# Last ternary layer of a transformer kernel split by token halves into two PSUM banks, its bias ahead of the deviation, and the layer normalisation issued as a three-operand VectorE instruction

### What is the reference?

```python
def _layernorm(x): (x - mean(x)) / sqrt(var(x) + 1e-5)

x = x + 0.5 * ffn0(_layernorm(x))     # layer A
x = x + attn0(_layernorm(x))          # layer B
x = x + 0.5 * ffn0(_layernorm(x))     # layer C
x = x + 0.5 * ternary(_layernorm(x))  # layer D: y = LN(x) @ w_eff.T + bias
x = x + attn1(_layernorm(x))          # layer E, 16 heads of 64
x = x + 0.5 * ternary(_layernorm(x))  # layer F, the last
```

### What was edited?

The last sequence's last layer is done by token halves: half 0 is transposed into bank 3 and half 1 into bank 7, each as soon as its own half of x is added; ScalarE copies each half by itself, TensorE projects each by itself and back into the same bank, and each half of the update waits for its own projection alone. In VectorE's list the bias addition of that sequence stands ahead of the reciprocal (the step "deviation"). And every normalisation of layers A, B, C and E (32 instructions) is now a scalar_tensor_tensor, whose second factor is the 1/deviation column repeated along the row, in place of a tensor_scalar with two per-partition scalars.

```diff
@@ ORDER, dve @@
-    b3.finish b3.deviation b3.bias b3.update
+    b3.finish b3.bias b3.deviation b3.update
@@ -536,8 +536,9 @@
         def ln_normalise(dve, q, s):
             dve.wait_ge(q["rstd"], s + 1)
             for j in range(J):
-                dve.tensor_scalar(xn[:, s, j, :], x[:, s, j, :], moments[:, s, j, 0:1], rstd[:, s, j:j + 1],
-                                  ALU.subtract, ALU.mult).then_inc(q["xn_ready"], 1)
+                dve.scalar_tensor_tensor(out=xn[:, s, j, :], in0=x[:, s, j, :], scalar=moments[:, s, j, 0:1],
+                                         in1=rstd[:, s, j:j + 1].to_broadcast([P, C]), op0=ALU.subtract,
+                                         op1=ALU.mult).then_inc(q["xn_ready"], 1)
 
         def add_bias(pool, q, s, row):
 
@@ -756,17 +757,18 @@
 
         def tern_bias_dve(dve, q, s):
 
-            dve.wait_ge(q["t_ready"], s + 1)
+            dve.wait_ge(q["t_ready"], s + 1 + (J - 1 if s == NB - 1 else 0))
             dve.wait_ge(q["moments"], J * (s + 1))
             dve.tensor_tensor(x[:, s], x[:, s], btern_b[:, :].unsqueeze(1).to_broadcast([P, J, C]),
                               ALU.add).then_inc(q["bias_added"], 1)
 
-        def tern_update(dve, q, s, y):
-            dve.wait_ge(q["y_ready"], s + 1)
+        def tern_update(dve, q, s, y, halved=False):
             dve.wait_ge(q["rstd"], s + 1)
             dve.wait_ge(q["bias_added"], s + 1)
             for j in range(J):
-                dve.scalar_tensor_tensor(out=x[:, s, j, :], in0=y[:, j, :], scalar=rstd[:, s, j:j + 1],
+                if halved or j == 0:
+                    dve.wait_ge(q["y_ready"], s + 1 + j)
+                dve.scalar_tensor_tensor(out=x[:, s, j, :], in0=y(j), scalar=rstd[:, s, j:j + 1],
                                          in1=x[:, s, j, :], op0=ALU.mult, op1=ALU.add).then_inc(q["updated"], 1)
 
         def tern_layer(at, q, before):
@@ -795,7 +797,7 @@
                 elif step == "moments":
                     ln_moments(eng, q, s)
                 elif step == "update":
-                    tern_update(eng, q, s, two(bank_b(s, at)))
+                    tern_update(eng, q, s, lambda j: two(bank_b(s, at))[:, j, :])
 
             def pool(eng, step, s):
                 if step == "deviation":
@@ -874,6 +876,9 @@
 
         def out_bank(t, j):
             return halves(MISC if t.m < EARLY_QUADS else Q_BANK if t.last and j else LATE_BANK)
+
+        def end_half(j):
+            return banks[LATE_BANK if j else MISC][:, 0:P]
 
         def tile_rows(g):
             return slice(g * Q4, (g + 1) * Q4)
@@ -1046,16 +1051,24 @@
 
                     for _ in range(KEEP_WARM):
                         eng.transpose(banks[S_BANK[0]][:, 0:P], ident[:, :], ident[:, :])
-                eng.wait_ge(q["x_added"], QUADS * (b + 1) + (J - 1 if b == NB - 1 else 0))
-                turn_x(eng, b, halves(MISC)).then_inc(t_f["t_ready"], 1)
+                if b < NB - 1:
+                    eng.wait_ge(q["x_added"], QUADS * (b + 1))
+                    turn_x(eng, b, halves(MISC)).then_inc(t_f["t_ready"], 1)
+                else:
+                    for j in range(J):
+                        eng.wait_ge(q["x_added"], QUADS * (b + 1) + j)
+                        eng.transpose(end_half(j), x[:, b, j, :], ident[:, :]).then_inc(t_f["t_ready"], 1)
 
             def tern_project(b):
                 wait_misc_drained(eng, f"b{b}.project")
                 eng.wait_ge(t_f["xT_ready"], b + 1)
                 for j in range(J):
-                    mm = eng.matmul(halves(MISC)[:, j, :], xT[:, b, 1 + j * P:1 + (j + 1) * P], wT[:, TW, :],
-                                    start=True, stop=True)
-                mm.then_inc(t_f["y_ready"], 1)
+                    if b == NB - 1:
+                        eng.wait_ge(t_f["xT_ready"], b + 1 + j)
+                    mm = eng.matmul(end_half(j) if b == NB - 1 else halves(MISC)[:, j, :],
+                                    xT[:, b, 1 + j * P:1 + (j + 1) * P], wT[:, TW, :], start=True, stop=True)
+                    if b == NB - 1 or j == J - 1:
+                        mm.then_inc(t_f["y_ready"], 1)
 
             def pair(step, t):
                 if step in ("max0", "max1"):
@@ -1132,9 +1145,13 @@
                         eng.wait_ge(q["pv_ready"], 2 * ((b - 1) * QUADS + (part // J + 1) * (QUADS // G)))
                     eng.copy(v1[:, j, heads, :], banks[MISC][:, :].rearrange("p (h c) -> p h c", c=D)
                              ).then_inc(q["v_copied"], 1)
-                elif step == "turned":
+                elif step == "turned" and b < NB - 1:
                     eng.wait_ge(t_f["t_ready"], b + 1)
                     eng.copy(xT[:, b, 1:1 + S], banks[MISC][:, 0:S]).then_inc(t_f["xT_ready"], 1)
+                elif step == "turned":
+                    for j in range(J):
+                        eng.wait_ge(t_f["t_ready"], b + 1 + j)
+                        eng.copy(xT[:, b, 1 + j * P:1 + (j + 1) * P], end_half(j)).then_inc(t_f["xT_ready"], 1)
                 elif step == "roots":
                     eng.wait_ge(q["exp_ready"], 2 * NB * PAIRS)
                     eng.activation(root[:, 0:1], eps[:, :], ACT.Sqrt).then_inc(q["roots_loaded"], 1)
@@ -1214,7 +1231,8 @@
                     eng.wait_ge(t_f["var_ready"], b + 1)
                     eng.reciprocal(rstd[:, b, :], root[:, :]).then_inc(t_f["rstd"], 1)
                 elif step == "update":
-                    tern_update(eng, t_f, b, halves(MISC))
+                    tern_update(eng, t_f, b, end_half if b == NB - 1 else lambda j: halves(MISC)[:, j, :],
+                                halved=b == NB - 1)
             return dict(n=pair, m=quad, b=batch)
 
         def attn1_pool(eng):
```

### What did one profiled run look like?

The page is one execution under the profiler, slowest core; times in us unless marked ns, Lnnn a source line. Parts: engine busy times, 40 slices in busy tenths (PEclk is TensorE's granted clock), DMA queues, the critical chain, the costliest instruction groups (busy, mean ns, idle before and its releaser), DMA issues.

```text
span 213.3 us, 7026 instructions; the slowest of 8 cores (212.6 to 213.3 us)
## 1 busy us (share of the span) xinstructions
PE 203.3 (95%) x1822; PEld 169.6 (80%) x1822; DVE 157.1 (74%) x434; ACT 126.8 (59%) x304; POOL 105.7 (50%) x170
## 2 busy tenths in 40 slices
PE   5999999998999999999999999999999999999982
PEld 5898898787798867988687897879797797878662
DVE  4778699788899687779675785967776686766453
ACT  5557776556649773675557674846567664745521
POOL 7333414848627761856644355564455643452400
PEclk9999999999999999999999999999999999999998
DMA  4865000006999989688269999466866679360001
GB/s 91 222 202 146 0 0 6 0 0 147 226 224 229 222 186 230 160 206 194 68 144 227 217 217 220 98 168 164 185 151 157 157 172 225 94 148 0 5 9 41
DMA packets 18754, 29.63 MB, mean 139 GB/s; under 512 B 2698, under 2 KB 14492, under 8 KB 18588
## 3 DMA queue, kind: packets, MB, share of 16 engines
q1 hardware_dynamic: 18568, 29.12, 58.7%
q10 hardware_dynamic: 148, 0.07, 0.3%
HBM read 3.49 MB, written 0.52 MB: 19 GB/s over the span
## 4 chain that ended last, share of the span: by engine, by line
PE 81%; DVE 6%; issue 6%; ACT 3%; POOL 2%; DVEq 1%; ACTq 0%; POOLq 0%
PE bank L978 13%; PE bank L937 8%; PE bank L963 8%; PE bank L1021 7%; PE bank L964 7%; PE bank L920 4%; PE bank L996 4%; PE bank L921 3%; PE bank L922 3%; PE bank L949 2%; PE bank L366 2%; PE bank L1039 2%; PE bank L1040 2%; PE bank L551 2%; PE bank L1041 2%
## 5 line engine op out<-in xcount | busy, mean ns | idle before, releaser
L1233 POOL TENSOR_TENSOR key_sums<-w_raw 128x256 f32<-128x256 f32 x62 | 44.8, 733 | 40.8 <-ACT w_raw L1102 40.5
L1154 DVE TENSOR_REDUCE nm<-bank 128x2 fp32r<-128x512 f32 x64 | 44.0, 688 | 19.4 <-PE bank L937 16.6
L1102 ACT ACTIVATE w_raw<-bank 128x512 f32<-128x512 f32 x64 | 37.4, 594 | 30.2 <-PE bank L964 28.8
L963 PE MATMUL bank<-qk_parts 128*128 128x256 f32 x128 | 34.2, 293 | 0.4 <-ACT w_raw L1102 0.2
L1227 POOL TENSOR_TENSOR halves_of<-k_sum,halves_of 128x256 fp32r<-128x256 f32 x32 | 23.3, 733 | 22.1 <-ACT halves_of L1117 21.9
L964 PE MATMUL bank<-qk_parts 128*128 128x256 f32 x128 | 32.7, 281 | 0.0
L978 PE MATMUL bank<-w_raw,v 128*32 128x256 f32 x512 | 31.7, 380 | 0.0
L1110 ACT CAST qk_parts<-bank 1x256 fp32r<-1x256 f32 x64 | 23.3, 363 | 10.9 <-PE bank L949 9.3
L937 PE MATMUL bank<-qk_parts 128*128 128x256 f32 x128 | 28.3, 303 | 0.5 <-DVE nm L1154 0.3
L963 PEld LDWEIGHTS bank<-qk_parts 128*128 128x128 f32 x128 | 24.2, 189 | 3.4 <-issue 3.0
L978 PEld LDWEIGHTS bank<-w_raw,v 128*32 128x32 f32 x512 | 16.6, 110 | 10.3 <-issue 0.2
(11 more groups left out here) (153 smaller groups left out, 417.8 us busy)
## 6 DMA issues: line engine op xcount, KB each, us to landing
qk_parts<-halves_of SPq DMA_DIRECT2D x64, 256.0 KB, 4.2
qk_parts<-halves_of SPq DMA_DIRECT2D x64, 128.0 KB, 3.7
w_raw<-in_L_attn_W_qkv SPq DMA_DIRECT2D x1, 1536.0 KB, 9.8
x<-in_x SPq DMA_DIRECT2D x4, 128.0 KB, 4.1
wout<-in_L_attn_W_out SPq DMA_DIRECT2D x8, 64.0 KB
out<-x SPq DMA_DIRECT2D x4, 128.0 KB, 2.8
w_raw<-in_L_attn_w_qkv SPq DMA_DIRECT2D x1, 192.0 KB, 4.2
pos<-position_table SPq DMA_DIRECT2D x2, 64.0 KB
```

Of the source, the lines that this page charges most:

```text
L963: eng.matmul(out, k_parts[:, par, t.at, keys], q_twice[:, par, t.at, :], start=True, stop=False)
L1102: eng.activation(p1[:, t.exp_at, par, :, :], halves(S_BANK[par], S), ACT.Exp, scale=ATTN1_SCALE).then_inc(q["exp_ready"], 1)
L1154: eng.tensor_reduce(nm1[:, t.slot, :, M_ROW[par]], halves(MAX_BANK, S), AX_X, ALU.max, negate=True).then_inc(q["max_ready"], 1)
L1233: eng.tensor_tensor(key_sums[:, t.n // 2 % 2, 2 * (t.n % 2) + par, :], p1[:, t.exp_at, par, 0, :], p1[:, t.exp_at, par, 1, :], ALU.add).th ...
```

### What were the times without the change?

| what | us |
|---|---|
| median of 3 runs | 215.14 |
| lowest of them | 214.99 |
| profiled execution, own time | 215.27 |
| its span (slowest core; the cores lie at 212.6 to 213.3) | 213.3 |
| busy: TensorE / VectorE / ScalarE / GpSimd | 203.3 / 157.1 / 126.8 / 105.7 |
| the 32 normalisations on VectorE, shortest / median / longest | 0.330 / 0.344 / 0.794 |
| a pair of normalisations at 17.00, and one at 20.42 | 0.60, 1.04 |
| GpSimd's bias addition from 20.29 | 0.72 |

### What happened to the run time?

Change in run time: +0.24%.

| what | before | changed |
|---|---|---|
| median, us | 215.00 | 215.52 |
| ratio, 95% interval | | 1.0024, 1.0014 to 1.0033 |
| spans of the eight cores, us | 212.6 to 213.3 | 212.9 to 214.1 |
| VectorE's last update of x ends, mean of the cores | 210.90 | 211.09 |
| from the start of the last o_T product to that end, mean of the cores | 5.04 | 4.58 |

The changed kernel is slower by 0.24%, some 0.5 us. The forecast was 214.3 us, with 215.1 as the upper bound. One of the 12 executions before and two of the 12 changed took 233 us or more, with the cores of one die at a lower granted clock (0.82 to 0.93 in the changed kernel's two); the ratio leaves them out.

A forecast was written before the change was run, and what follows sets the result against it. TensorE was taken as the bound, busy 203.3 of 213.3 us. From 215.14 us, 0.45 at the end and 0.4 from the normalisations came off, giving 214.3 us, between 213.3 and 215.1, with 0.97 for within 2%.

The forecast's parts named there:

- The end of the kernel: Last sequence's last layer: halved projection and earlier bias addition start the update at 210.0 in place of 210.44, 0.45 us off.
- the bias addition (0.43 us) moves into VectorE's idle time: At the end: it fills 0.78 us of idle time before the reciprocal, so the update can start after the reciprocal, 209.73.
- transposition by halves starts nothing earlier: At the end: eight unread transpositions run until 208.57 us, while both halves of x are added by 208.10.
- the last projection ends about 0.3 us earlier: At the end: the second half's projection is half of the four passes, so it comes about 0.3 us before 210.21.
- The normalisation's price: Layers A, B, C, E: 350 ns in place of 450 for 32 instructions, 3.2 us less on VectorE.
- if the new form is not held up by GpSimd: Condition on the normalisations' saving of 32 times 0.1, 3.2 us on VectorE.
- the ways to be slower: New form over 350 ns or held up, TensorE waiting; half of another 100 ns each gives 216.3 us; slower, chance 0.01.
- How much passes on: Normalisations: an eighth to a quarter of VectorE's 3.2 us reaches the kernel time, about 0.4 us.

### Why was the prediction wrong?

**Main cause.** The three-operand normalisation is longer, not shorter, than tensor_scalar wherever one of GpSimd's instructions of 128x256 holds it up, and the early layers pass that on whole. With this form alone the kernel took 215.71 us against 215.06 (ratio 1.0030, 1.0019 to 1.0040); the halved last layer alone gave 214.69 us (0.9977, 0.9966 to 0.9987). The loss is larger than the gain, and the two together measured 1.0024.

**The end of the kernel: the size right, one of its terms not.** The forecast put 0.45 us on the end, because the bias addition (0.43 us) moves into VectorE's idle time ahead of the reciprocal and the update waits for half of the projection. In the traces the stretch from the last attention product to the last update's end fell from 5.04 to 4.58 us in the changed kernel, and as far with that part alone. The forecast that transposition by halves starts nothing earlier held too: the eight unread transpositions are still what runs ahead of it. What did not hold is that the last projection ends about 0.3 us earlier: counted from the last addition to x, its four passes end only 0.09 us earlier (2.00 against 2.09 us, mean of the cores). The update gained because it waits for the first half alone (0.34 us), and 0.14 us came from something that the forecast did not name: the wait for the projection now stands behind the update's two other waits, which used to be run through after it. That these come to 0.48 us beside a forecast of 0.45 us is in part luck. By the rows of the kernel before, where the bias addition ended at 210.15 us and the projection at 210.21 us, neither the halves nor the earlier bias addition could bring all of this alone: the update, which began at 210.44 us, would still have waited for the other. That is argued from the rows; no run separates them.

**The normalisation's price: wrong, and this turned the sign.** The forecast took 350 ns for every normalisation, from a single three-operand instruction beside which GpSimd ran nothing larger than 128x2, and set it against a mean of 450 ns that is made of nine pairs of about 0.60 us and seven of 0.71 to 1.44 us. That compares an undisturbed instruction of one form with disturbed ones of the other. Pair by pair the new form is 0.61 against 0.60 us where GpSimd is out of the way, and 0.07 to 0.12 us longer where it is not; busy time rose from 13.1 to 13.8 us in place of falling to about 10. With the new form in the seven long pairs only, the kernel took 215.68 us, within 0.03 us of the one with all 16. That GpSimd is what holds both forms up was shown by taking its work away: with its bias additions cut to one channel the pairs of 1.04, 1.44, 0.80 and 1.28 us fell to 0.59 to 0.61 us in the old form and to 0.60 to 0.65 us in the new one, while the pairs beside other GpSimd work stayed long in both. The forecast had this as its condition ("if the new form is not held up by GpSimd") and no row that spoke for it. It had named the hold-ups among the ways to be slower, and sized that way at 216.3 us, from half of another 100 ns on each; the measured 22 ns in the mean gave 215.5.

**Where the extra time lies.** A held normalisation of the old form ends 0.08 us after GpSimd's instruction, one of the new form 0.15 us after it, in each of the ten cases on each of the eight cores. That is the 0.07 us; where two of GpSimd's instructions follow each other, the second is itself some 0.04 us later, which gives 0.11 to 0.12 us.

The Trainium skill has the rule that decides the condition ("SBUF — State Buffer", section "Who interferes with whom"): VectorE and GpSimd share one pair of SBUF ports; a VectorE instruction with two SBUF inputs contends with a GpSimd instruction that reads SBUF, and tensor_scalar contends through its 2-port mode; whichever issues first holds the other off. The traces agree for GpSimd's instructions of 128x256: the pair that began 0.13 us after a GpSimd addition of 0.72 us took 1.04 us in the one form and 1.11 us in the other, and about 0.60 us in the old form once that addition was cut. Beside GpSimd's instructions of 128x2 the pairs stayed at 0.60 and 0.61 us. By that rule a change from the one form to the other frees nothing, since 1/deviation repeated along the row is a second SBUF input.

**How much passes on: wrong.** The forecast took TensorE's 203.3 busy us of 213.3 and VectorE's 6% of the chain of waits, and passed on an eighth to a quarter of 3.2 us; the 0.4 us in its sum is the eighth. In fact the shift follows the growth of the pairs one for one until 82 us: +0.33 us at 47 us, +0.45 after the pair of 48 us, +0.57 after that of 56 us, +0.65 after that of 76 us, for growths of 0.11, 0.12 and 0.07 us in these three. From there on nothing was passed on: a growth of 0.07 us in the pair at 101 us shifted nothing. The windows of core 3 are in keeping with this, though they do not prove it. The kernel before (us; busy of TensorE, its weight loads, VectorE, ScalarE, GpSimd; clock, DMA share, GB/s):

```profile
20.00:60.00 40.00, 38.41 (x245) 32.87 (x245) 33.76 (x112) 24.84 (x70) 22.89 (x38) 1.00 0.25 58
60.00:82.00 22.00, 21.24 (x197) 17.68 (x200) 18.62 (x49) 15.38 (x38) 13.36 (x21) 1.00 0.98 213
82.00:200.00 118.00, 117.54 (x1194) 96.42 (x1187) 84.96 (x201) 71.41 (x164) 59.99 (x87) 1.00 0.69 159
```

Up to 82 us TensorE is busy 96 to 97% of the time and VectorE 84 to 85%; behind it TensorE is full (117.54 of 118 us) and VectorE at 72%. TensorE is the busier engine in every stretch, so its share of the whole span said little on what a longer VectorE instruction would cost in the first 82 us, where 15 of the 16 pairs lie. The two errors needed each other for the result: a growth of 0.7 us, passed on at an eighth to a quarter, would have cost 0.1 to 0.2 us and left some 214.8 us, inside the forecast's range.

**The sum.** +0.65 us ahead of the end and -0.46 us at it leave +0.19 us at the last update in the two profiled executions. The medians are 0.52 us apart, with an interval of 0.3 to 0.7 us; the two parts timed alone add up to +0.65 - 0.37 = +0.28 us. These agree about as well as their intervals allow, and where the remaining 0.2 to 0.3 us lie, if it is more than spread, is open. Two leads are on record. From the last update to the end of the span the two kernels with halves took 2.31 and 2.34 us in their traces (mean of the cores), the kernel before 2.21 us and the form alone 2.18 us. And by the mean span of the eight cores, over the executions that the ratios use, the parts nearly add up: 213.08 us before, 213.69 with the form alone and 212.79 with the halved layer alone, timed together, and 213.41 with both, timed apart from them. The slowest core, which sets the time, is at 213.37, 213.99, 213.15 and 213.96 us. Open as well is why a held three-operand instruction needs 0.15 us after its release and a tensor_scalar 0.08 us, when unheld ones differ by 0.01 us in a pair.

### What carries over to other kernels?

Before a price is taken from another instruction of the same shape, look at what ran beside it and beside the ones that it shall replace: a mean of 450 ns here was two populations, pairs of 0.60 us alone and up to 1.44 us beside GpSimd, and changing the form helped neither. Where such pairs lie on a stretch that passes their length on, the thing to move is GpSimd's work: cutting its bias additions (which also shortens GpSimd itself, and leaves out part of the result) took 2.5 us off, against 0.65 us lost by the change of form. And take the share that is passed on from the stretch where the instruction runs, not from the span: one for one up to 82 us, none at 101 us. Last, put the wait that ends last behind the others in the list: that alone fits 0.14 us of the gain at the end, though no run has it by itself.

### What was not expected of the hardware?

A VectorE instruction's price depends on its neighbour on GpSimd in steps: 0.60 us for an undisturbed pair of 128x128 normalisations, 0.71 to 1.13 us where GpSimd's work on 128x256 beside it ends during the first of the two, 1.28 to 1.56 us where a second such instruction of GpSimd follows. The two forms, alike to 0.01 us when undisturbed, differ by up to 0.12 us under it. GpSimd hardly notices: its additions of a bias took 0.72 to 0.73 us beside either form, and only two in a row beside a pair went from 1.50 to 1.54 us (two key remainders in a row from 1.42 to 1.46 us).
